# Differential cross-attention: maximum subtraction and exponential for two tiles in one operation, value products one step later

## The chip, the cores and the metric

The kernel runs on one core of one Trainium2 chip. The metric is the device time of the whole program in microseconds (us), the median of several runs. The program is one launch that computes twelve sublayers one after another; the change touches one of them.

## The reference, cut to what matters

`x` is (8, 64, 256) float32, the context is (8, 1601, 128). Twelve sublayers each add their result to `x`: cross-attention, self-attention and feed-forward, four times over. The seventh (`L2_xattn`) is a cross-attention of 16 heads of width 16 whose last 16 context rows have key and value weights of their own ("differential"); the other 1585 context rows go through this computation, for each of the 8 batches:

```
q = ln(layernorm(x) @ Wq + bq)               # 64 queries, normalised per head
k = ln(ctx @ Wk + bk);  v = ctx @ Wv + bv    # keys normalised per head
s = einsum('bhqd,bhkd->bhqk', q, k) * SCALE
p = softmax(s, axis=-1)                      # exp(s - max) / sum
out = einsum('bhqk,bhkd->bhqd', p, v)        # then @ Wo + bo, added to x
```

## The kernel before, in words

One function, `context_columns`, makes the long part of all four cross-attentions. It is called with `kind` "rms", "mask" (twice) and "dca"; the change acts on `kind == "dca"`, the differential one, alone. The scores stand transposed: context rows on the partitions, 8 heads x 64 queries = 512 columns. A *tile* is 128 context rows by 512 columns (the thirteenth of a group has 49 rows). A *group* `g` is one batch and one half of the heads: NT = 13 tiles. There are NG = 16 groups and NI = 208 tiles. Two groups make a batch `s`.

Every engine runs the same loop `for i in STEPS`, and in step `i` does its part of several tiles of different ages. The order on an engine is the order of the code in that loop; engines are held together by semaphores only. In step `i`, before the change:

- **TensorE (PE)**: scores of tile `i` (L685); value products of tile `i - VAL`, VAL = 19 (L702); in every second step the projection of one tile of a later batch to keys and values (L593); four times in 13 steps the transposes of a *quad* of finished key tiles (L604); and once per group the transposes of the running maximum `top` (L724), the spreading of the maximum `most` over the partitions (L733), the transposes of the column sums `acc` (L744) and the spreading of their inverse (L754).
- **VectorE (DVE)**: running maximum with tile `i - 1` (L956), subtraction of the maximum from tile `i - SUB`, SUB = 17 (L916), in every second step the key bias (L900) and in the others the per-head sum of squares (L906); once per group the maximum's reduction (L970), the sum's (L979) with its reciprocal (L987), and the division of the group's value products (L1003).
- **ScalarE (ACT)**: exponential of tile `i - EXP`, EXP = 18 (L834); the finished keys of a quad to `keysT` (L806); copy of the scores of tile `i` from PSUM to the ring `probs` (L860); at a group's end the copy of its value products (L816); values kept (L792) or keys squared (L799).
- **GpSimd (POOL)**: column sums of tile `i - ADD`, ADD = 20 (L1043 for a group's first tile, L1046 for the others), normalisation of the keys (L1031) in 13 of every 26 steps and its preparation, and the inverse's placing in `rest_apart` (L1057), which waits for L987.

`probs` is a ring of 22 tiles. One PSUM bank, `T_BANK`, serves in turn all the transposes that are not `most`: quads, maximum, sum, inverse. The function `turned_before(i)` names the last user before step `i`, and PE waits until that user's result has been read: for the sum until L979 is done, for the inverse until L1003 is done:

```
for name, late in (("most_ready", NT + LAG), ("sum_ready", NT + ADD), ("divided", NT + ADD + 3)):
    if due(j, late) is not None:
        return S[name], due(j, late) + 1
```

`due(i, late)` is true in step `13*g + late`. So the sum's transposes stand in PE's step 13g + 33, L979 in DVE's step 13g + 34; the inverse's spreading in PE's step 13g + 36, the division L1003 in DVE's step 13g + NT + VAL + DIVIDE = 13g + 37. The quads stand at steps of their own, which do not depend on VAL or ADD: of each group one in step 13g + 35 and one in step 13g + 38 (and two more in 13g + 29 and 13g + 31). Before a step's scores PE waits for the maximum of tile `i - 2`, DVE's maximum of tile `i` waits for ACT's copy of tile `i`, and ACT's copy of tile `i` waits until POOL has summed tile `i - 22`.

Of the kernel before, what the change touches and what calls it, by code (L numbers as in the profile page):

```python
# [8 lines left out]
ALU = mybir.AluOpType  # L9
ACT = mybir.ActivationFunctionType  # L10
# [383 lines left out]
def context_columns(nc, M, A, kind, scale, W, source, out=None):  # L394
# [3 lines left out]
    N = HG * SEQ  # L398
# [4 lines left out]
    NG = U * BATCH  # L403
    NI = NG * NT
    LAG = 1 if dca else 0
    SUB, EXP, VAL = NT + 3 + LAG, NT + 4 + LAG, NT + 5 + LAG
    RING, BANKS, KEYS = 22 if dca else 20, 2 if dca else 3, 3 if norm else 2
    V_BANKS, M_BANKS = ((3, 7), (5, 6)) if kind == "mask" else ((4,), (6,)) if dca else ((3,), (5,))
    T_BANK, X_BANK = (5, 7) if dca else (4, 6)
# [7 lines left out]
    with ExitStack() as ctx:  # L417
# [24 lines left out]
        with stage(nc, "ready", "scored", "rest_stored", "rest_loaded",  "inverted", "joined", "pool_step","by_act",  # L442
# [9 lines left out]
            def at(i):  # L452

                g, t = divmod(i, NT)
                lo, hi = tiles[t]
                return g, g // U, t, lo, hi, hi - lo

            def due(i, late):

# [3 lines left out]
            def wait_kept(engine, i):  # L463

                g, t = divmod(i, NT)
                mine = [x for x in range(NT) if (x in BY_ACT) == (t in BY_ACT)]
                engine.wait_ge(S["by_act"] if t in BY_ACT else S["by_dve"], g * len(mine) + len([x for x in mine if x <= t]))
# [102 lines left out]
            def _(pe):  # L570
# [96 lines left out]
                for i in STEPS:  # L667
# [23 lines left out]
                    if 0 <= i - VAL < NI:  # L691
                        j = i - VAL
                        g, s, t, lo, hi, m = at(j)
                        if j % SPAN == 0 and not dca:
                            pe.wait_ge(rows_in[s % 2], 16 * (s // 2 + 1))
                        if t == 0 and g >= len(V_BANKS):
                            pe.wait_ge(S["value_kept"], g + 1 - len(V_BANKS))
                        pe.wait_ge(S["exped"], j + 1)
                        if dca:
                            for b in range(4):  # L700
                                d = P * (g % U) + 32 * b
                                last = nc.tensor.matmul(M.bank[V_BANKS[g % len(V_BANKS)]][32 * b:32 * b + 32, 0:P], vals[0:m, s % 3, t, d:d + 32],  # L702
                                                        probs[0:m, j % RING, b * P:(b + 1) * P], start=t == 0,
                                                        stop=t == NT - 1)
                        else:
                            last = nc.tensor.matmul(M.bank[V_BANKS[g % len(V_BANKS)]], rows[0:m, s % 2, t, :], probs[0:m, j % RING, :],  # L706
                                                    start=t == 0, stop=t == NT - 1)
                        last.then_inc(S["valued"], 1)
# [19 lines left out]
                    if g is not None:  # L728
                        pe.wait_ge(S["most_ready"], g + 1)
                        if g >= len(M_BANKS):  # L730
                            pe.wait_ge(S["shifted"], NT * (g + 1 - len(M_BANKS)))
                        for b in range(4):
                            last = nc.tensor.transpose(M.bank[M_BANKS[g % len(M_BANKS)]][:, b * P:(b + 1) * P],  # L733
                                                       most[:, g % 2, b:b + 1].broadcast_to([P, P]), M.ident[:, :])
                        last.then_inc(S["most_spread"], 1)
# [42 lines left out]
            def _(act):  # L778
# [47 lines left out]
                for i in STEPS:  # L826
                    if kind == "mask":
                        keep_group(due(i, NT + VAL))
                    if 0 <= i - EXP < NI:
                        g, s, t, lo, hi, m = at(i - EXP)  # L830
                        x = probs[0:m, (i - EXP) % RING, :]
                        act.wait_ge(S["shifted"], i - EXP + 1)
                        bias = hidden[0:m, s, t:t + 1] if kind == "mask" else 0.0
                        nc.scalar.activation(x, x, ACT.Exp, bias=bias, scale=scale).then_inc(S["exped"], 1)  # L834
# [51 lines left out]
            def _(dve):  # L886
# [22 lines left out]
                def subtract_most(i):  # L909
                    if 0 <= i - SUB < NI:  # L910
                        g, s, t, lo, hi, m = at(i - SUB)
                        x = probs[0:m, (i - SUB) % RING, :]
                        wait_kept(dve, i - SUB)
                        if t == 0:
                            dve.wait_ge(S["most_spread"], g + 1)
                        nc.vector.tensor_tensor(x, x, M.bank[M_BANKS[g % len(M_BANKS)]][0:m, :], ALU.subtract).then_inc(S["shifted"], 1)  # L916
# [9 lines left out]
                for i in STEPS:  # L926
# [3 lines left out]
                    if 0 <= n < NI:  # L930
# [24 lines left out]
                        else:  # L955
                            last = nc.vector.tensor_tensor(halves(x), kept if norm else bank, halves(x), ALU.max)  # L956
                        last.then_inc(S["maxed"], 1)
                    if dca:
                        subtract_most(i)
                    if half_of(i - 1):  # L960
                        reduce_half(*half_of(i - 1))
                    if key_tile(i, 0):
# [52 lines left out]
            def _(pool):  # L1015
# [18 lines left out]
                for i in STEPS:  # L1034
                    if 0 <= i - ADD < NI:
                        j = i - ADD
                        g, s, t, lo, hi, m = at(j)
                        a, x = acc[0:m, g % 2, :], probs[0:m, j % RING, :]
                        pool.wait_ge(S["exped"], j + 1)
                        if t == 0:  # L1040
                            if g >= 2:
                                pool.wait_ge(S["sum_turned"], g - 1)
                            nc.gpsimd.tensor_copy(a, x).then_inc(S["summed"], 1)  # L1043
                        else:
                            pool.wait_ge(S["summed"], j)
                            nc.gpsimd.tensor_tensor(a, a, x, ALU.add).then_inc(S["summed"], 1)  # L1046
                    s = key_stats(i, 5 if dca else 3)
                    if s is not None:
                        inverse_root(s)
                    if key_scale(i):  # L1050
                        scale_keys(*key_scale(i))
                    g = due(i, NT + ADD + 2)
                    if dca and g is not None:
                        pool.wait_ge(S["inverted"], g + 1)
                        if g >= 2:
                            pool.wait_ge(S["rest_spread"], g - 1)
                        nc.gpsimd.tensor_tensor(apart[:, g % 2, :, :], rest[:, g % 2, :].unsqueeze(2).broadcast_to([P, 4, 32]),  # L1057
                                                pair[:, :].unsqueeze(1).broadcast_to([P, 4, 32]),
                                                ALU.mult).then_inc(S["rest_ready"], 1)
                    g = due(i, NT + ADD + 5)  # L1060
                    if dca and g is not None:
                        pool.wait_ge(S["divided"], g + 1)
                        x, o = part[:, g % 2, :], M.OT[:, g % U, g // U * SEQ:(g // U + 1) * SEQ]
                        step(nc.gpsimd.tensor_tensor(o, o, x[:, 0:SEQ], ALU.add))
                        nc.gpsimd.tensor_tensor(o, o, x[:, SEQ:P], ALU.add).then_inc(S["joined"], 1)
# [2119 lines left out]
```

## Time and profile before

| what | value |
|---|---|
| median of 3 runs | 3206.86 us (3204.13 to 3208.07) |
| the profiled execution, its own time | 3200.88 us |
| its span in the trace | 3199.1 us |
| the differential loop, first scores to last sum | 1974 to 2382 us of the span |
| PE busy over the whole span | 87% |

The profiled execution is 6 us below the median of the three timed runs. Times in traces are us from the span's start. Consecutive operations of one engine overlap in the records: one of 0.68 us is followed 0.60 us after its start by the next.

### The profile page before, as it was taken

How to read it: one execution, taken by the hardware profiler on the slowest of the kernel's cores; microseconds unless marked ns; L12 is line 12 of the kernel's file. 1: busy time of each engine (PE TensorE's matmuls, PEld its weight loads, DVE VectorE, ACT ScalarE, POOL GpSimd, SP SyncE). 2: the span in 40 equal slices, each digit the busy share in tenths (PEclk: the TensorE clock that was granted, in tenths of full speed). 3: DMA queues.
4: the chain of work that ended last, by engine and by line, in shares of the span. 5: the costliest groups of instructions: out<-in, count | busy, mean ns of one | idle time of the engine just before them, and what ended most of it. 6: DMA issues, size and time to landing. Idle time of an engine off the chain costs nothing. (4 is left out here: it accounts for less than half of the span.)

```text
span 3199.1 us, 35448 instructions
## 1 busy us (share of the span) xinstructions
PE 2790.5 (87%) x10690; PEld 1439.6 (45%) x10690; DVE 2230.0 (70%) x3565; ACT 1638.0 (51%) x3310; POOL 1266.4 (40%) x1120
## 2 busy tenths in 40 slices
PE   7999999999989899999990237999857899999896
PEld 3344444444546665444450123444434544445464
DVE  4688888888546543888859655898866278886343
ACT  3556555565434224666631114888743266665233
POOL 0023333335500000776747001888961057676002
PEclk9999999999989899999995667999978999999898
DMA  2100000000070101111111010000000311110401
GB/s 115 40 0 22 21 22 1 21 22 11 1 207 3 64 1 43 42 52 42 35 42 39 10 42 21 12 22 12 2 18 31 122 28 42 52 45 11 125 1 47
DMA packets 82445, 119.01 MB, mean 37 GB/s; under 512 B 20912, under 2 KB 66896, under 8 KB 81104
## 3 DMA queue, kind: packets, MB, share of 16 engines
q1 hardware_dynamic: 82256, 116.75, 11.9%
q8 instruction: 87, 1.43, 0.2%
q14 instruction: 102, 0.84, 0.1%
HBM read 115.61 MB, written 1.11 MB: 36 GB/s over the span
## 5 line engine op out<-in xcount | busy, mean ns | idle before, releaser
L1046 POOL TENSOR_TENSOR acc<-acc,probs 128x512 f32<-128x512 f32 (+2 forms) x768 | 1010.5, 1316 | 567.0 <-ACT probs L834 525.9
L706 PE MATMUL psum<-probs,ctx_rows 128*128 128x512 f32 (+1 forms) x1248 | 637.6, 593 | 3.6 <-ACT probs L834 3.5
L688 PE MATMUL psum<-QT,ctxT 128*128 128x512 f32 (+1 forms) x1248 | 633.1, 593 | 3.0 <-PEq L56 1.9
L916 DVE TENSOR_TENSOR probs<-probs,psum 128x512 f32<-128x512 f32 (+2 forms) x832 | 559.2, 676 | 7.3 <-PE psum L733 7.0
L860 ACT COPY probs<-psum 128x512 f32<-128x512 f32 (+2 forms) x624 | 362.0, 580 | 182.0 <-PE psum L688 148.7
L579 PE MATMUL psum<-wk_sb,ctxT 128*128 128x512 f32 (+1 forms) x832 | 388.0, 594 | 5.0 <-ACT ksq L783 3.8
L952 DVE SCALAR_TENSOR_TENSOR top<-psum,hidden,top 128x512 f32<-128x512 f32 (+1 forms) x384 | 287.9, 750 | 110.9 <-ACT probs L860 108.0
L706 PEld LDWEIGHTS psum<-probs,ctx_rows 128*128 128x128 f32 (+1 forms) x1248 | 235.8, 190 | 287.3 <-issue 267.1
L783 ACT ACTIVATE ksq<-psum 128x1024 f32<-128x1024 f32 (+1 forms) x208 | 212.8, 1023 | 278.0 <-PE psum L579 278.0
L834 ACT ACTIVATE probs<-probs,hidden 128x512 f32<-128x512 f32 (+1 forms) x416 | 298.9, 723 | 82.0 <-DVE probs L916 78.5
L688 PEld LDWEIGHTS psum<-QT,ctxT 128*128 128x128 f32 (+1 forms) x1248 | 218.7, 186 | 237.9 <-issue 213.5
L834 ACT ACTIVATE probs<-probs 128x512 f32<-128x512 f32 (+2 forms) x416 | 261.0, 629 | 61.5 <-DVE probs L916 58.0
L1043 POOL COPY acc<-probs 128x512 f32<-128x512 f32 x64 | 39.4, 615 | 625.7 <-ACT probs L834 625.7
L891 DVE TENSOR_REDUCE key_var<-ksq 128x8 f32<-128x1024 f32 (+1 forms) x208 | 251.9, 1211 | 16.3 <-ACT ksq L783 16.3
L579 PEld LDWEIGHTS psum<-wk_sb,ctxT 128*128 128x128 f32 (+1 forms) x832 | 153.2, 186 | 212.7 <-issue 161.7
L956 DVE TENSOR_TENSOR top<-probs,top 128x512 f32<-128x512 f32 x192 | 147.8, 770 | 98.4 <-ACT probs L856 94.0
L685 PE MATMUL psum<-QT,keysT 64*128 64x256 f32 (+1 forms) x832 | 147.3, 429 | 8.8 <-DVE top L956 6.4
L1021 POOL TENSOR_SCALAR key_aid<-key_var 128x208 f32<-128x208 f32 x16 | 7.8, 485 | 364.0 <-ACT rk L843 363.0
L956 DVE TENSOR_TENSOR top<-psum,top 128x512 f32<-128x512 f32 x192 | 130.7, 681 | 7.1 <-ACT probs L860 7.1
L593 PE MATMUL psum<-wkv,ctxT 128*128 128x512 f32 (+1 forms) x208 | 121.1, 671 | 11.3 <-ACT vals L792 8.7
L856 ACT ACTIVATE probs<-psum,rk 128x64 f32<-128x64 f32 x512 | 110.9, 332 | 0.8 <-PE psum L688 0.8
L3045 POOL TENSOR_TENSOR X<-X,z 128x256 f32<-128x256 f32 x32 | 23.3, 727 | 218.6 <-ACT z L3035 217.4
(457 smaller groups left out, 3807.5 us busy)
## 6 DMA issues: line engine op xcount, KB each, us to landing
ctx_rows<-in_ctx_rows SPq DMA_DIRECT2D x24, 832.0 KB, 4.5
ctxT<-in_ctx_T SPq DMA_DIRECT2D x24, 800.5 KB, 5.1
inverse<-inverses SPq DMA_DIRECT2D x32, 256.0 KB, 3.9
ctxT<-in_ctx_T SPq DMA_DIRECT2D x8, 792.5 KB, 4.4
wqT<-in_L_xattn_WqT SPq DMA_DIRECT2D x2, 2048.0 KB, 10.0
wo<-in_L_xattn_Wo SPq DMA_DIRECT2D x2, 2048.0 KB, 16.6
wd<-in_L_ffn_wd SPq DMA_DIRECT2D x1, 3072.0 KB, 12.3
wq_sb<-in_L_xattn_Wq SPq DMA_DIRECT2D x1, 2048.0 KB, 7.7
```

The source lines that it names most:

```text
L579: last = nc.tensor.matmul(M.bank[bank + j][0:hi - lo, :], ctxT[:, s % KEYS, lo:hi], wk[:, half * HALF + j * BANK:half * HALF + (j + 1) * B ...
L685: last = nc.tensor.matmul(M.bank[2 * (i % BANKS) + a][0:m, 0:N // 2], keysT[row, g % U, lo:hi], M.QT[row, s, q:q + HG // 2, :], start=True ...
L688: last = nc.tensor.matmul(M.bank[i % BANKS][0:m, :], key, M.QT[:, s, HG * (g % U):HG * (g % U + 1), :], start=True, stop=True)
L706: last = nc.tensor.matmul(M.bank[V_BANKS[g % len(V_BANKS)]], rows[0:m, s % 2, t, :], probs[0:m, j % RING, :], start=t == 0, stop=t == NT - 1)
L783: nc.scalar.square(ksq[0:hi - lo, v % 2, :], flat[0:hi - lo, bank * BANK:bank * BANK + HALF]).then_inc(S["squared"], 1)
L834: nc.scalar.activation(x, x, ACT.Exp, bias=bias, scale=scale).then_inc(S["exped"], 1)
L860: nc.scalar.copy(halves(probs[0:m, i % RING, :]), scores_of(i, m)).then_inc(S["by_act"], 1)
L891: nc.vector.tensor_reduce(var[0:hi - lo, s % SLOTS, t, HG * half:HG * (half + 1)], ksq[0:hi - lo, v % 2, :].rearrange("p (h d) -> p h d", ...
L916: nc.vector.tensor_tensor(x, x, M.bank[M_BANKS[g % len(M_BANKS)]][0:m, :], ALU.subtract).then_inc(S["shifted"], 1)
L952: last = nc.vector.scalar_tensor_tensor(x, bank, hidden[0:m, s, t:t + 1], x, ALU.add, ALU.max)
L956: last = nc.vector.tensor_tensor(halves(x), kept if norm else bank, halves(x), ALU.max)
L1046: nc.gpsimd.tensor_tensor(a, a, x, ALU.add).then_inc(S["summed"], 1)
```

## The change

For `dca` alone: DVE subtracts the maximum from two tiles by one operation of 1024 columns, the maximum's bank being read twice through a broadcast, and ACT takes both tiles' exponential by one operation. The pair is tiles t-1 and t of a group for t = 1, 3, ... 11, in the step of tile t; the thirteenth tile stays alone. Where the pair lies over the ring's end it stays two operations. VAL becomes NT + 7 = 20, and since ADD = VAL + LAG it becomes 21; `done(j)` counts operations in place of tiles in the waits.

```diff
-    SUB, EXP, VAL = NT + 3 + LAG, NT + 4 + LAG, NT + 5 + LAG
+    SUB, EXP, VAL = NT + 3 + LAG, NT + 4 + LAG, NT + 5 + 2 * LAG
...
+            def pair_at(j):
+                if not 0 <= j < NI:
+                    return []
+                if not dca or j % NT == NT - 1:
+                    return [j]
+                return [j - 1, j] if j % NT % 2 else []
...
+            def side_by_side(js):
+                m = min(at(j)[5] for j in js)
+                if len(js) == 2 and js[0] % RING + 1 == js[1] % RING:
+                    return [(m, probs[0:m, js[0] % RING:js[1] % RING + 1, :])]
+                return [(at(j)[5], probs[0:at(j)[5], j % RING, :].unsqueeze(1)) for j in js]
...
-                        pe.wait_ge(S["exped"], j + 1)
+                        pe.wait_ge(S["exped"], done(j))
...
+                    if dca and pair_at(i - EXP):
+                        js = pair_at(i - EXP)
+                        act.wait_ge(S["shifted"], done(js[-1]))
+                        for m, x in side_by_side(js):
+                            last = nc.scalar.activation(x, x, ACT.Exp, bias=0.0, scale=scale)
+                        last.then_inc(S["exped"], 1)
...
-                    if dca:
-                        subtract_most(i)
+                    if dca and pair_at(i - SUB):
+                        js = pair_at(i - SUB)
+                        g = js[-1] // NT
+                        wait_kept(dve, js[-1])
+                        dve.wait_ge(S["most_spread"], g + 1)
+                        for m, x in side_by_side(js):
+                            most_of = M.bank[M_BANKS[g % len(M_BANKS)]][0:m, :].unsqueeze(1).broadcast_to([m, x.shape[1], N])
+                            last = nc.vector.tensor_tensor(x, x, most_of, ALU.subtract)
+                        last.then_inc(S["shifted"], 1)
```

Of the 96 pairs 90 become one operation of 1024 columns, and 6, which lie over the ring's end, stay two of 512.

What stands where on the engines is seen best at one place. PE before, steps 85 to 88, from the sum's transposes (`acc`) to the spreading of the inverse (`rest_apart`); `kn` is a quad of keys, `QT,keysT` scores, `probs,vals` value products, `wkv,ctxT` a projection:

```order
L744 MATMUL psum<-ident,acc 128x128 x4
L685 MATMUL psum<-QT,keysT 128x256 x2
L702 MATMUL psum<-probs,vals 32x128 x4
L593 MATMUL psum<-wkv,ctxT 128x512
L685 MATMUL psum<-QT,keysT 128x256 x2
L702 MATMUL psum<-probs,vals 32x128 x4
L604 MATMUL psum<-ident,kn 128x128 x4
L685 MATMUL psum<-QT,keysT 128x256 x2
L702 MATMUL psum<-probs,vals 32x128 x4
L593 MATMUL psum<-wkv,ctxT 49x512
L754 MATMUL psum<-ident,rest_apart 32x128 x4
```

PE after the change, the same quad, with the new file's line numbers (L617 is the projection, L768 the sum, L709 scores, L726 values, L628 the quad, L778 the inverse):

```order
L617 MATMUL psum<-wkv,ctxT 128x512
L768 MATMUL psum<-ident,acc 128x128 x4
L709 MATMUL psum<-QT,keysT 128x256 x2
L726 MATMUL psum<-probs,vals 32x128 x4
L628 MATMUL psum<-ident,kn 128x128 x4
L709 MATMUL psum<-QT,keysT 128x256 x2
L726 MATMUL psum<-probs,vals 32x128 x4
L617 MATMUL psum<-wkv,ctxT 49x512
L709 MATMUL psum<-QT,keysT 128x256 x2
L726 MATMUL psum<-probs,vals 32x128 x4
L778 MATMUL psum<-ident,rest_apart 32x128 x4
```

The sum's transposes moved one step later, so that one step's scores and value products stand between them and the quad, where two steps' and a projection stood; the inverse's spreading moved one step later too.

DVE before, steps 86 to 88, around the sum's reduction L979 (`rest<-psum`):

```order
L956 TENSOR_TENSOR top<-psum,top 128x512
L916 TENSOR_TENSOR probs<-probs,psum 128x512
L900 TENSOR_TENSOR kn<-psum,krow 128x256
L979 TENSOR_REDUCE rest<-psum 128x4
L987 RECIPROCAL rest<-rest 128x4
L956 TENSOR_TENSOR top<-psum,top 128x512
L916 TENSOR_TENSOR probs<-probs,psum 128x512
L906 TENSOR_REDUCE key_var<-ksq 128x16
```

DVE after the change, the same steps (L986 is the maximum, L930 the key bias, L995 the subtraction, L936 the sum of squares, L1016 the sum's reduction):

```order
L986 TENSOR_TENSOR top<-psum,top 128x512
L930 TENSOR_TENSOR kn<-psum,krow 128x256
L986 TENSOR_TENSOR top<-psum,top 128x512
L995 TENSOR_TENSOR probs<-probs,psum 128x1024
L936 TENSOR_REDUCE key_var<-ksq 128x16
L1016 TENSOR_REDUCE rest<-psum 128x4
L1024 RECIPROCAL rest<-rest 128x4
L986 TENSOR_TENSOR top<-psum,top 128x512
```

The sum's reduction moved from the end of step 86 to the end of step 87, behind one more maximum, a pair's subtraction and a sum of squares, and the subtraction of step 86 is gone.

## Rows read from the trace of the kernel before

**Rows 1.** Windows: stretch, length, busy of each engine, granted clock, DMA share, GB/s.

```profile
2040.00:2285.00 245.00, 235.50 (x2032) 107.48 (x2034) 221.01 (x433) 209.38 (x453) 218.59 (x252) 1.00 0.04 13
```

**Rows 2.** Waits in 2040 to 2280: who waited for whom, total us, times, longest.

```profile
PE psum L754 <- ACT keysT L806: 2.4, 5, 0.5
PE psum L685 <- DVE top L956: 2.0, 10, 0.2
...
PE psum L604 <- POOL kn L1031: 1.9, 5, 0.6
PE psum L733 <- DVE probs L916: 1.9, 5, 0.5
```

**Rows 3.** Groups by shape in 2040 to 2280: count, busy us, mean ns.

```profile
L916 DVE TENSOR_TENSOR probs<-probs,psum 128x512 f32<-128x512 f32 x118 | 79.8, 677 | 0.0
L834 ACT ACTIVATE probs<-probs 128x512 f32<-128x512 f32 x118 | 74.7, 633 | 13.7 <-DVE probs L916 11.5
...
L900 DVE TENSOR_TENSOR kn<-psum,krow 128x256 f32<-128x256 f32 x60 | 25.4, 423 | 22.2 <-PE psum L593 22.2
L799 ACT ACTIVATE ksq<-kn 128x256 f32<-128x256 f32 x59 | 25.2, 427 | 0.0
...
L916 DVE TENSOR_TENSOR probs<-probs,psum 49x512 f32<-49x512 f32 x10 | 6.7, 670 | 0.0
...
L1003 DVE TENSOR_TENSOR value_part<-value_part,psum 128x128 f32<-128x128 f32 x9 | 2.5, 274 | 0.0
```

**Rows 4.** The page, costliest groups: a ScalarE square of 1024 columns.

```profile
L783 ACT ACTIVATE ksq<-psum 128x1024 f32<-128x1024 f32 (+1 forms) x208 | 212.8, 1023 | 278.0 <-PE psum L579 278.0
```

**Rows 5.** Timeline of all engines, 2126 to 2134: start, us, instruction, idle before.

```profile
2125.58 0.63 ACT L834 ACTIVATE probs<-probs 128x512 f32<-128x512 f32 x1
...
2126.12 0.38 ACT L806 ACTIVATE keysT<-psum,key_gain 128x49 f32<-128x49 f32 x1
...
2128.14 0.66 PE L744 MATMUL psum<-ident,acc 128*128 128x128 f32 x4
2128.19 0.68 DVE L916 TENSOR_TENSOR probs<-probs,psum 128x512 f32<-128x512 f32 x1
...
2128.79 0.41 DVE L906 TENSOR_REDUCE key_var<-ksq 128x16 f32<-128x256 f32 x1
...
2129.12 0.68 DVE L956 TENSOR_TENSOR top<-psum,top 128x512 f32<-128x512 f32 x1
...
2129.71 1.12 PE L593 MATMUL psum<-wkv,ctxT 128*128 128x512 f32 x2
...
2130.77 0.70 PE L685 MATMUL psum<-QT,keysT 64*128 64x256 f32 x4
2130.88 0.42 DVE L900 TENSOR_TENSOR kn<-psum,krow 128x256 f32<-128x256 f32 x1 [0.48 <-PE psum L593]
2131.22 0.68 DVE L979 TENSOR_REDUCE rest<-psum 128x4 f32<-128x512 f32 x1
2131.40 0.43 PE L702 MATMUL psum<-probs,vals 128*32 128x128 f32 x8
...
2131.95 0.66 PE L604 MATMUL psum<-ident,kn 128*128 128x128 f32 x4
```

**Rows 6.** Timeline, 2309 to 2322: the last batch's keys, POOL late.

```profile
2315.46 0.63 PE L604 MATMUL psum<-ident,kn 128*128 128x128 f32 x4 [2.73 <-POOL kn L1031]
...
2318.05 0.58 ACT L860 COPY probs<-psum 128x512 f32<-128x512 f32 x1 [1.14 <-PE psum L685]
```

**Rows 7.** Timeline, 2343 to 2380: POOL at the loop's end, and a copy of scores.

```profile
2343.56 0.57 ACT L860 COPY probs<-psum 128x512 f32<-128x512 f32 x1
...
2345.08 0.40 POOL L1057 TENSOR_TENSOR rest_apart<-rest,pair 128x128 f32<-128x128 f32 x1 [1.39 <-DVE rest L987]
...
2368.38 9.67 POOL L1046 TENSOR_TENSOR acc<-acc,probs 128x512 f32<-128x512 f32 x7
...
2378.11 1.12 PE L744 MATMUL psum<-ident,acc 128*128 128x128 f32 x4 [9.18 <-POOL acc L1046]
```

More of the change, by code:

```diff
@@ L456, in at, with pairs_done, done @@
                 return g, g // U, t, lo, hi, hi - lo
+            def pair_at(j):
[4 more added lines that the diff above has]
+                return [j - 1, j] if j % NT % 2 else []
+            def pairs_done(j):
+                g, t = divmod(j, NT)
+                return g * ((NT + 1) // 2) + t // 2 + 1
+            def done(j):
+                return pairs_done(j) if dca else j + 1
+            def side_by_side(js):
[3 more added lines that the diff above has]
+                return [(at(j)[5], probs[0:at(j)[5], j % RING, :].unsqueeze(1)) for j in js]
             def due(i, late):
@@ L730, in _ @@
                         if g >= len(M_BANKS):
-                            pe.wait_ge(S["shifted"], NT * (g + 1 - len(M_BANKS)))
+                            pe.wait_ge(S["shifted"], done(NT * (g + 1 - len(M_BANKS)) - 1))
                         for b in range(4):
@@ L828, in _ @@
                         keep_group(due(i, NT + VAL))
-                    if 0 <= i - EXP < NI:
+                    if dca and pair_at(i - EXP):
[4 more added lines that the diff above has]
+                        last.then_inc(S["exped"], 1)
+                    if not dca and 0 <= i - EXP < NI:
                         g, s, t, lo, hi, m = at(i - EXP)
@@ L1038, in _ @@
                         a, x = acc[0:m, g % 2, :], probs[0:m, j % RING, :]
-                        pool.wait_ge(S["exped"], j + 1)
+                        pool.wait_ge(S["exped"], done(j))
                         if t == 0:
```

## The prediction, made before the changed kernel ran

> **What bounds the kernel now.** The change acts on one loop, so I read the windows of that loop first [rows 1]. In 245 us of its steady part PE is busy 235.5 us (96%) at a granted clock of 1.00, DVE 221.0 (90%), POOL 218.6 (89%), ACT 209.4 (85%). All four are nearly full, so the share alone does not decide; the waits do. The chain that ended last covers only the very end of the program and says nothing of this stretch. In the list of waits for 2040 to 2280 [rows 2] PE waited for others 8.2 us in 240 (2.4 + 2.0 + 1.9 + 1.9), always half a microsecond or so at a time. The groups by shape count 118 + 10 = 128 subtractions in those 240 us [rows 3], so a step lasts 1.875 us and a batch of 26 steps 48.8 us; PE's waits are 1.65 us of a batch. **PE's own work sets the rate**, and whoever makes PE wait adds to the time; whoever gets faster beside it gives at most those 1.65 us per batch. In the timeline [rows 5] the reader is to see how little room one place has: DVE's reduction L979 starts at 2131.22 and ends at 2131.90, and PE's quad L604 starts at 2131.95, right behind it. That quad needs the bank that L979 reads.
>
> Two places are not of this kind. After about step 164 no keys are projected any more, PE's steps are short, and POOL, with a key normalisation beside each sum, is late: PE waited 2.73 us for it [rows 6]. And at the loop's end POOL alone has work: it waits for L987 until 2345.08 (1.39 us) and then works through its sums until 2378.11 [rows 7]. What follows starts after that.
>
> **The merged operations.** A subtraction of 512 columns takes 0.677 us and one of 256 columns (the key bias) 0.423 [rows 3]: 0.99 ns a column. 1024 columns make 0.677 + 0.51 = 1.19 us. On DVE the next operation starts 0.60 us after a 512-column one (2128.19 to 2128.79), 0.08 before its end [rows 5], so a pair occupies 1.11 in place of 1.20: 0.09 saved, 8 us over 90 pairs. ACT's slope is (1.023 - 0.427)/768 = 0.78 ns a column [rows 3, 4], so a pair's exponential is 0.633 + 0.40 = 1.03 us, the next starts after 0.94 in place of 2 x 0.54 (2125.58 to 2126.12) [rows 5]: 0.14 saved, 13 us over 90 pairs. Neither engine sets the rate, so I count both at nothing in the steady part; their cover is PE's work.
>
> The fixed part of an operation is what is saved. The Trainium skill ("VectorE: DVE Perf Modes", section on the trn2 errata) gives fp32 tensor_tensor as (N + 151)/0.96 ns; an estimate by it is 691 and 1224 ns, and 0.16 us saved a pair, which still lies on an engine that is not the bound. The page "Perfetto Trace Analysis" of the Trainium skill (Optimizing Scalar/DVE Operations) says that grouping helps where the engine is saturated, and that where it is not, but holds others up, breaking operations up may let work finish sooner. By that rule this change goes the wrong way; DVE here is 90% busy and PE starts right behind L979, so the trace agrees.
>
> **The sum moves next to the quad.** This is where I expect the time to go. VAL and ADD a step later shift the sum's transposes to step 13g + 34, L979 to DVE's step 13g + 35, the division L1003 to DVE's step 13g + 38. The quads stay in PE's steps 13g + 35 and 13g + 38. So PE's quad now waits for the reduction in DVE's *same* step, at that step's end, where it had a step's distance. I take each case from the point where PE is through with the projection (2130.77 in the shown place, where the next scores start), since the key bias waits for it and starts 0.11 us behind (2130.88) [rows 5]. PE's pieces there: projection 1.06 (2129.71 to 2130.77), scores 0.63 (to 2131.40), value products 0.36 and four transposes 0.59 (0.43 and 0.66 less the 0.07 by which records overlap). DVE's: bias 0.34, maximum 0.60, sum of squares 0.33, L979 0.68, division 0.28 [rows 3], a semaphore 0.05.
>
> - Even g, the quad in an odd step (steps 35, 61, 87, ...). In the shown place the sum's transposes no longer stand ahead of the projection, which ends at 2130.18. DVE: bias until 2130.63, then the maximum of tile 86, which needs ACT's copy 86. That copy stands behind the pair's exponential: subtraction 2128.19 to 2129.38, exponential from 2129.44, ACT free at 2130.38, copy (0.58) until 2130.96. So the maximum starts at 2131.0, the pair at 2131.6, the sum of squares at 2132.7, L979 ends at 2133.7. PE is ready at 2130.18 + 0.59 + 0.63 + 0.36 = 2131.76. It waits 2.0 us; 1.6 if the copy does not hold DVE up. I take 1.8.
> - Odd g, the quad in an even step, right behind a projection: 0.11 + 0.34 for the bias, L979 0.68, 0.05: 1.2 us of wait.
> - The second quad waits for the division: in even steps 0.11 + 0.34 + 0.28 + 0.05 = 0.8; in odd ones DVE needs 0.45 + 0.60 + 0.33 + 0.33 = 1.7, PE, with the inverse's spreading first, 0.36 + 0.63 + 0.36 = 1.35: 0.4.
> - Once a batch the first value product of a group waits for ACT's copy of the group before, now behind a pair: bias 0.45, maximum 0.60, pair 1.19, exponential 1.00 with its latency, small keys 0.28 (0.38 less the overlap of 0.1), copy 0.48, L816, of 128 columns like the division, 0.28 = 4.3, against PE's 4.0 (three times scores, two value products, the small quad 0.3, a projection): 0.3.
>
> Together 4.5 us a batch. Against it, two of PE's old waits go, for L754 no longer stands right behind a quad and the scores no longer meet a late maximum behind L979: (2.4 + 2.0)/4.9 = 0.9 us a batch [rows 2]. Net 3.6 us, five times until step 164: **+18 us**.
>
> **Behind step 164.** POOL waits there for L987, which comes a step later (1.5), but has one sum less ahead of its last keys (1.24): +0.3. New PE waits of this stretch vanish in the 2.73 us. Then, from step 186 on, steps lasted (2343.56 - 2318.05)/17 = 1.50 us [rows 6, 7]. Now there is a chain of two steps: maximum 0.60, pair 1.19, 0.06, exponential 0.94, copy 0.58, 0.03, then the next maximum: 3.4 us, 1.70 a step, with the single thirteenth tile 1.66. 17 x 0.16 = 2.7, and a quad waiting for L979 in step 191: +4. In the steady part the same chain, 3.4, is shorter than PE's two steps of 3.75 and hidden; beyond 3.75 it would not be.
>
> **The end.** POOL's last 33 us start at L987 of step 203, now in step 204 behind a maximum and a pair: 0.60 + 1.11, +1.9 with a little waiting. Sum: 18 + 0.3 + 4 + 1.9 = **+24 us**. The profiled execution took 3200.9 us and would take 3225; the three timed runs have their median 6 us higher, which makes 3231.
>
> Both ends of the unknown: if DVE runs ahead of my anchors (3.0 a batch) and all 1.65 of old waits go, 1.35 x 5 + 2 + 0.3 = +9. If nothing is given back, the waits are a quarter longer and the last steps lose twice as much, 5.6 x 5 + 0.3 + 8 + 1.9 = +38.
>
> **Rivals.**
>
> - *No change within 0.2% (6.4 us).* The value products get a step of room and the waits on DVE are absorbed: PE's other waits (1.65 a batch) shrink by as much as the new ones bring. For it: all four engines give and take 0.5 us everywhere. Against it: 4.5 is more than 1.65. Time 3204 to 3212. Chance 0.13.
> - *Faster.* DVE, 90% busy, is what PE waits for even now (L916, L956 [rows 2]); the 0.09 and 0.14 a pair let it run ahead, and L979 has ended when PE reaches the quad, although in the same step. Then the old waits go: -1.65 x 5 - 2.7 (the wait of [rows 6]) + 1.9 = -9: 3198. It decides at the order: DVE would have to be two microseconds ahead of PE, and the key bias, which waits for PE's projection (0.48 us in [rows 5]), keeps it from that. Chance 0.10.
> - *The pair's chain sets the rate everywhere.* ACT's keys of a full quad (about 0.66) between exponential and copy make the chain 3.4 + 0.66 = 4.1 us, over the 3.75 of two steps. If that held for all 75 pairs of the steady part: 0.35 x 75 = 26 on top of 24: 3257. For it: little room. Against it: only 4 of 26 steps have both. It decides at 3.75 us. Chance 0.12.
> - *As forecast*, +9 to +38: 3216 to 3245. Chance 0.65.
>
> **How the numbers follow.** The likeliest gives 3231. The range takes in the forecast's own and most of the case of no change below, and a part of the slow chain above: 3208 to 3247. A difference of 0.2% is about what the measurement can tell from none. Slower: 0.65 + 0.12 = 0.77; same 0.13; faster 0.10.
>
> **What would show it.** In the profile of the changed kernel: subtractions of 1.19 us and exponentials of 1.03, 90 each; a wait of PE's quad for L979's successor (`rest`) of 1 to 2 us, once a group up to step 191, and one for the division of 0.3 to 0.7; PE's busy share in the steady part down from 96% to about 90%; steps of about 2.0 us in place of 1.875 there and 1.66 behind step 186. I am wrong if PE's quads start without a wait for `rest`, or if PE waits in many steps for `top` (then it is the chain), or if the steady part is no longer than before.

## The result and the profile after

| | before | after |
|---|---|---|
| median of 4 runs | 3206.0 us (3204.1 to 3208.1) | 3252.0 us (3248.0 to 3253.1) |
| ratio, with its 95% interval | | 1.0141 (1.0123 to 1.0159) |
| span of the profiled execution | 3199.1 us | 3250.4 us |

The change costs 46 us. The forecast was +24 on the traced execution, 3231 on the median, with a range up to 3247: the direction was right, the size half of what came, and the time lies 5 us outside the range.

First the window of [rows 1], in the profile after (the length, the busy time of PE, PEld, DVE, ACT and POOL, the granted clock, DMA):

```profile
2040.00:2285.00 245.00, 216.81 (x1784) 95.59 (x1783) 192.35 (x329) 181.13 (x347) 191.70 (x222) 0.97 0.04 15
```

PE is busy 88% instead of 96%, and did 1784 matmuls in place of 2032. The groups by shape in 2040 to 2280 answer [rows 3]:

```profile
L995 DVE TENSOR_TENSOR probs<-probs,psum 128x1024 f32<-128x1024 f32 x49 | 59.2, 1208 | 0.0
L857 ACT ACTIVATE probs<-probs 128x1024 f32<-128x1024 f32 x48 | 50.8, 1059 | 20.3 <-DVE probs L995 20.3
...
L995 DVE TENSOR_TENSOR probs<-probs,psum 49x512 f32<-49x512 f32 x9 | 6.0, 669 | 0.0
L995 DVE TENSOR_TENSOR probs<-probs,psum 128x512 f32<-128x512 f32 x6 | 3.8, 676 | 0.0
```

49 pairs and 15 single tiles are 113 tiles in 240 us: a step lasts 2.12 us, where it was 1.875. The merged operations themselves are as cheap as forecast, 1.208 us and 1.059.

To compare like with like I cut the loop at two events that both kernels have: the first and the last copy of kept values (the "keys part", while PE projects keys), and the last joining of a batch's halves, which ends the "tail". After, and then before:

```profile
1939.30:2319.80 380.50, 330.70 (x2463) 143.08 (x2461) 282.17 (x500) 270.41 (x536) 261.21 (x306) 0.95 0.04 14
2319.80:2430.10 110.30, 79.52 (x771) 40.21 (x767) 68.57 (x98) 61.49 (x96) 88.08 (x94) 0.73 0.01 1
```

```profile
1939.50:2282.90 343.40, 320.50 (x2473) 141.90 (x2473) 285.03 (x567) 274.92 (x602) 261.45 (x306) 0.97 0.05 16
2282.90:2382.30 99.40, 69.43 (x759) 34.84 (x755) 69.06 (x121) 63.18 (x119) 87.38 (x95) 0.84 0.01 1
```

The keys part grew by 37.1 us and the tail by 10.9, together 48.0 of the 51.3 by which the spans differ; some 3.5 more lie behind the loop, where both kernels do the same work. PE had the same matmuls to do (2473 and 2463 records, 759 and 771), yet was busy 10.2 and 10.1 us longer, at a lower mean clock. The other part of the growth is waits. PE's waits in the keys part, which answer [rows 2], with total, times and longest:

```profile
PE psum L628 <- DVE rest L1016: 16.7, 11, 1.9
PE psum L617 <- ACT vals L816: 10.0, 16, 1.2
PE psum L757 <- DVE probs L995: 6.8, 11, 0.6
PE psum L709 <- DVE top L986: 6.1, 22, 0.7
PE psum L628 <- DVE value_part L1040: 5.3, 10, 0.7
PE psum L726 <- ACT value_part L840: 3.0, 11, 0.4
```

The same list of the kernel before, for the whole keys part:

```profile
PE psum L593 <- ACT vals L792: 8.7, 10, 1.2
PE psum L685 <- DVE top L956: 4.3, 16, 0.6
PE psum L733 <- DVE probs L916: 2.5, 6, 0.6
PE psum L754 <- ACT keysT L806: 2.4, 5, 0.5
PE psum L604 <- POOL kn L1031: 1.9, 5, 0.6
```

PE's waits add up to 48.5 us after and 20.4 before. Three kinds are new (16.7 + 5.3 + 3.0 = 25.0), two are gone (2.4 for `keysT` and 1.9 for POOL's keys, 4.3), and the others grew by 4.3 (L757), 1.8 (`top`) and 1.3 (`vals`).

The kind of place that [rows 5] shows, the quad of an even group, in the timeline (this pair lies over the ring's end and is two operations of 512 columns, 1.28 us; where it is one, of 1.21, the same wait is 1.84):

```profile
2091.06 1.28 DVE L995 TENSOR_TENSOR probs<-probs,psum 128x512 f32<-128x512 f32 x2
...
2092.26 0.41 DVE L936 TENSOR_REDUCE key_var<-ksq 128x16 f32<-128x256 f32 x1
...
2092.59 0.68 DVE L1016 TENSOR_REDUCE rest<-psum 128x4 f32<-128x512 f32 x1
...
2093.32 0.66 PE L628 MATMUL psum<-ident,kn 128*128 128x128 f32 x4 [1.90 <-DVE rest L1016]
...
2093.91 1.21 PE L709 MATMUL psum<-QT,keysT 64*128 64x256 f32 x4
```

Before, the quad started 0.05 us behind the reduction and without a wait. Now PE stands still for 1.90 us, and then something happens that I had no term for: the scores that follow take 1.21 us in place of 0.70. The windows show the granted clock of these microseconds:

```profile
2085.00:2093.00 8.00, 5.91 (x52) 2.52 (x44) 7.23 (x14) 6.38 (x14) 3.17 (x3) 1.00 0.01 2
2093.00:2098.00 5.00, 4.68 (x22) 1.66 (x22) 1.46 (x5) 2.20 (x5) 4.15 (x4) 0.66 0.00 0
2388.00:2396.00 8.00, 8.00 (x60) 3.57 (x58) 6.36 (x10) 4.34 (x7) 4.28 (x5) 0.50 0.01 2
```

The granted clock is 1.00 (the 2.4 GHz level) up to the wait and 0.66 behind it, a mixture of both levels; in 2388 to 2396 it is 0.50, the 1.2 GHz level throughout, and PE looks 100% busy at work that takes less time at 2.4 GHz. The Trainium skill ("Perfetto Trace Analysis", Matmul Optimizations) says that TensorE's power follows its utilisation and that matmuls should come back to back; by that rule a wait costs more than its own length, and at this place the trace agrees (0.70 to 1.21 us).

It does not follow every wait. The six quads of even groups in the keys part wait 1.84 to 1.90 us. Behind four of them (2037.53, 2093.32, 2203.31 and 2260.39) the granted clock of the next 5 us is 0.50 to 0.68; behind the other two (2149.19 and 2316.00) it is 1.00, and so it is behind the five quads of odd groups, which wait 1.11 or 1.12 us. One of the two without a fall:

```profile
2149.19 0.66 PE L628 MATMUL psum<-ident,kn 128*128 128x128 f32 x4 [1.84 <-DVE rest L1016]
2149.77 0.70 PE L709 MATMUL psum<-QT,keysT 64*128 64x256 f32 x4
```

The line of [rows 4] has again 1023 ns, and PE's waits for POOL's keys in the tail, 4.0 us with the 2.73 of [rows 6], are gone; a single one of 2.3 us for `rest` and two for the division (2.0) have come. Last, what answers [rows 7], POOL at the loop's end:

```profile
2392.93 0.40 POOL L1094 TENSOR_TENSOR rest_apart<-rest,pair 128x128 f32<-128x128 f32 x1 [1.87 <-DVE rest L1024]
```

```profile
2425.95 1.11 PE L768 MATMUL psum<-ident,acc 128*128 128x128 f32 x4 [8.21 <-POOL acc L1083]
```

From POOL's L1094 to the last sum's transposes it is 33.02 us, as before (33.03, [rows 7]). So all of the tail's growth lies ahead of it.

### The profile page after: what moved, and what is told of

It reads as the page before. It is cut to its first block and busy times, and to the rows that moved or that the text cites. A ratio compares the mean times of both kernels' runs of the same rounds, so it can differ in the third digit from the quotient of the medians.

```text
span 3250.4 us, 35364 instructions
## 1 busy us (share of the span) xinstructions
PE 2813.3 (87%) x10690; PEld 1447.7 (45%) x10690; DVE 2226.2 (68%) x3475; ACT 1631.8 (50%) x3220; POOL 1267.0 (39%) x1120
## 3 DMA queue, kind: packets, MB, share of 16 engines
HBM read 115.61 MB, written 1.11 MB: 36 GB/s over the span
## 5 line engine op out<-in xcount | busy, mean ns | idle before, releaser
L946 DVE TENSOR_TENSOR probs<-probs,psum 128x512 f32<-128x512 f32 (+1 forms) x624 | 419.0, 676 | 2.8 <-PE psum L757 2.6
L807 ACT ACTIVATE ksq<-psum 128x1024 f32<-128x1024 f32 (+1 forms) x208 | 212.8, 1023 | 278.0 <-PE psum L603 278.0
L986 DVE TENSOR_TENSOR top<-probs,top 128x512 f32<-128x512 f32 x192 | 147.8, 770 | 98.5 <-ACT probs L886 94.1
L709 PE MATMUL psum<-QT,keysT 64*128 64x256 f32 (+1 forms) x832 | 155.2, 449 | 11.2 <-DVE top L986 10.0
L986 DVE TENSOR_TENSOR top<-psum,top 128x512 f32<-128x512 f32 x192 | 131.2, 683 | 44.1 <-ACT probs L890 43.2
L857 ACT ACTIVATE probs<-probs 128x1024 f32<-128x1024 f32 (+2 forms) x118 | 112.1, 956 | 59.3 <-DVE probs L995 58.5
L864 ACT ACTIVATE probs<-probs 128x512 f32<-128x512 f32 (+1 forms) x208 | 129.9, 625 | 23.6 <-DVE probs L946 23.6
L617 PE MATMUL psum<-wkv,ctxT 128*128 128x512 f32 (+1 forms) x208 | 124.2, 687 | 12.0 <-ACT vals L816 10.0
L995 DVE TENSOR_TENSOR probs<-probs,psum 128x1024 f32<-128x1024 f32 (+2 forms) x118 | 126.8, 1082 | 1.3 <-PE psum L757 1.3
## 6 DMA issues: line engine op xcount, KB each, us to landing
wo<-in_L_xattn_Wo SPq DMA_DIRECT2D x2, 2048.0 KB, 16.7
```

Of the source, the lines that this page charges most:

```text
L709: last = nc.tensor.matmul(M.bank[2 * (i % BANKS) + a][0:m, 0:N // 2], keysT[row, g % U, lo:hi], M.QT[row, s, q:q + HG // 2, :], start=True ...
L807: nc.scalar.square(ksq[0:hi - lo, v % 2, :], flat[0:hi - lo, bank * BANK:bank * BANK + HALF]).then_inc(S["squared"], 1)
```

## The experiments

Times are medians, and each + is the distance from runs of the kernel before on the same chip (3202.5 to 3204.3 us; 3206.0 beside the changed kernel). The experiments ran on several chips, so those on different chips are compared by these distances. The first theory is the forecast's: the sum's reduction stands in the same step as the quad (the *order*). Its rival: the *pairs* hold things up themselves, by a chain from a maximum over the pair's subtraction, its exponential and the copy of scores to the next maximum. Half the change was undone at a time.

**e1_shift_only**: only the later step, no pairs.

```diff
-    SUB, EXP, VAL = NT + 3 + LAG, NT + 4 + LAG, NT + 5 + LAG
+    SUB, EXP, VAL = NT + 3 + LAG, NT + 4 + LAG, NT + 5 + 2 * LAG
```

> The kernel before with one edit: VAL = 20 and so ADD = 21; no pairs. Theory S (the sum's reduction and the division now fall into the same step as the quad of keys that waits for them, and TensorE's clock falls after such a wait): the quads wait for `rest` about 1.2 us each and for the division about 0.6 us each, 11 times in the part with projections, single subtractions making the first somewhat shorter than the 1.5 us of the changed kernel; with a clock that falls now and then, 3232 us, between 3225 and 3242. Theory P (the long operations of the pairs hold up the chain maximum, subtraction, exponential, copy): without pairs the time stays that of before, 3203 to 3212 us.

3224.4 us, +20.6, ratio 1.0064 (1.0045 to 1.0083). Its waits in the keys part:

```profile
PE psum L604 <- DVE rest L979: 12.8, 11, 1.2
PE psum L604 <- DVE value_part L1003: 8.3, 10, 1.0
...
PE psum L733 <- DVE probs L916: 3.7, 6, 0.6
```

The forecast's mechanism is there and costs 21 us, but that is less than half of 46; the time lies just under the expected range.

**e2_pairs_sum_back**: the changed kernel, with the sum and the division put back to their old steps.

```diff
-    ADD = VAL + LAG
+    ADD = VAL
...
-            DIVIDE = 6 if kind == "mask" else 4 + LAG
+            DIVIDE = 6 if kind == "mask" else 4
```

> The changed kernel with pairs and VAL = 20, but ADD = 20 and the division where it was (DIVIDE 4 in place of 5), so that sum, inverse and division stand in the steps of before. Theory S: the waits of the quads for `rest` and for the division go, the granted clock in the steady part returns to 1.00, and the time is that of before within 6 us: 3200 to 3212 us; the steps behind the last projection may keep 2 to 4 us of loss from the pair's chain. Theory P: the pairs are still there, 3238 to 3252 us.

3229.2 us, +25.4, ratio 1.0082 (1.0065 to 1.0098), between both theories: the pairs alone cost 25 us. PE's waits in the keys part are now others:

```profile
PE psum L778 <- ACT keysT L830: 8.9, 11, 0.9
PE psum L709 <- DVE top L986: 8.2, 21, 0.7
PE psum L757 <- DVE probs L995: 6.8, 11, 0.6
PE psum L726 <- ACT value_part L840: 3.1, 11, 0.4
```

Except for `top` they come eleven times, once a group, and `keysT`, `probs` of L757 and `value_part` stand 6.5, 4.3 and 3.1 us above the kernel before. By these counts the pair's chain does not slow every step; it runs out of room where a group changes and the thirteenth tile, the reductions and the full quad come on top.

**e3_values_late**: before, with the value products alone a step later (VAL 20, sum and division where they were).

> The kernel before with VAL = 20, ADD = 20 and the division where it was; no pairs. Only the value products move by one step. Both theories: 3203 to 3212 us; the difference to e2 is what the pairs alone cost or give: by S within 5 us, by P 30 us or more.

3204.4 us, ratio 1.0000 (0.9991 to 1.0009). The value products' own place costs nothing. With e1, e2 and the change the parts add up: keys part +18.7 (e1) and +19.1 (e2) against +37.1, tail +0.7 and +9.7 against +10.9.

**e4_pairs_only**: the changed kernel with VAL = 19 again, which also brings ADD back to 20.

> The changed kernel with VAL = 19 and ADD = 20 as before: pairs without any shift. The first tile's value products of each pair then need an exponential of ScalarE's same step. Theory S: no waits for `rest`, but TensorE waits for the pair's exponential in about 90 steps, 0.1 to 0.4 us each: 3215 to 3245 us. Theory P: no less than the changed kernel, 3250 us or more.

3265.3 us, ratio 1.0195 (1.0177 to 1.0213). The forecast's theory (3215 to 3245) missed, that of the pairs (3250 or more) held. The exponential of a pair's first tile now comes in the very step of its value products:

```profile
PE psum L726 <- ACT probs L857: 52.5, 51, 1.7
```

So the later value products are what pairs need: sum and division stand here where e2 has them, and the change costs 61 us in place of 25.

**e5, e6, e7**: what in the pairs costs it, all against e2. In e5_split_in_place both tiles stay in one step but as two operations of 512 columns that each give a signal; in e6_exp_pairs only the exponentials are merged; in e7_sub_pairs only the subtractions. The core of e5:

```diff
-                        for m, x in side_by_side(js):
-                            most_of = M.bank[M_BANKS[g % len(M_BANKS)]][0:m, :].unsqueeze(1).broadcast_to([m, x.shape[1], N])
-                            last = nc.vector.tensor_tensor(x, x, most_of, ALU.subtract)
-                        last.then_inc(S["shifted"], 1)
+                        for j in js:
+                            m = at(j)[5]
+                            x = probs[0:m, j % RING, :]
+                            nc.vector.tensor_tensor(x, x, M.bank[M_BANKS[g % len(M_BANKS)]][0:m, :], ALU.subtract).then_inc(S["shifted"], 1)
```

> e2 (pairs, with sum and division where they were) with every pair's subtraction and exponential made as two operations of 512 columns in the same place, each with its own signal. Theory C (what costs in e2 is that two tiles' work stands together between a maximum and the next copy, in order): VectorE still starts the next maximum 1.2 us after the first subtraction, ScalarE can begin the first exponential 0.5 us sooner, so e2's loss of 25 us shrinks but stays: 3212 to 3224 us. Theory W (the operation of 1024 columns, with its maximum read by broadcast, is itself what disturbs): 3201 to 3209 us.

> e2 with the subtractions as before the change, one tile per step, and only the exponentials in pairs. Theory C: the subtraction between maximum and exponential is short again (0.68 for 1.21 us) and only the exponential is long: between a third and a half of e2's loss, 3208 to 3216 us. Theory W with VectorE at fault: 3201 to 3208 us.

> e2 with only the subtractions in pairs; ScalarE makes the two exponentials in the pair's step as two operations, both behind the pair's one signal. Theory C: the chain is as long as in e2 (two exponentials occupy 1.08 us for 0.94), so the same loss or a little more: 3227 to 3236 us. A theory by which ScalarE's long operation is at fault: 3208 us or less.

e5 3217.4 us (ratio 1.0039, 1.0024 to 1.0054), e6 3211.6 (1.0024, 1.0015 to 1.0033), e7 3232.9 (1.0087, 1.007 to 1.0104). Each theory of the chain held. Two subtractions and two exponentials in one step, with a signal each, cost 13.1 us. Joining the subtractions alone costs 15.5 more (e7 against e5), since ACT then cannot begin the first exponential until both are through; with both joined it is 12.3 more (e2 against e5). The exponentials in pairs cost 7.3 alone. The Trainium skill ("Perfetto Trace Analysis", Optimizing Scalar/DVE Operations) says that where such an engine is not saturated but holds others up, breaking operations up may let work finish sooner; e5 agrees, with 12 us given back by the split.

**e8_filled**: is the longer busy time of PE a cost of its own? The changed kernel with 28 filler matmuls of 256 columns on PE ahead of the quads that wait for the sum, two or three each.

```diff
+                        if key_quad(i, 0)[2] == 0 and 35 <= i <= 165:
+                            for _ in range(3 if i % 2 else 2):
+                                nc.tensor.matmul(M.bank[V_BANKS[0]][:, P:3 * P], M.ident[:, :], wkv[:, 0:2 * P],
+                                                 start=False, stop=False)
```

> The changed kernel with matrix products that nobody reads (256 columns, float32) ahead of each quad that waits for the sum's reduction: three in odd steps, two in even ones, 22 or so in all, into columns of the value bank that nobody uses. Output unchanged. Theory K (the granted clock falls because TensorE idles there): the granted clock of the steady part goes from 0.97 to 1.00 and the time falls by up to 11 us, to 3241 to 3247 us. If the clock falls for another reason, 3250 to 3256 us.

3243.3 us, +39.0 where the changed kernel has +46.0; ratio to before 1.0119 (1.0104 to 1.0134), an interval that overlaps the changed kernel's. The traces say it more clearly. The keys part is 7.4 us shorter, although PE does more there, the clock falls behind none of these waits any more, and the part's mean is 0.97 again in place of 0.95:

```profile
1942.90:2316.00 373.10, 336.56 (x2519) 151.39 (x2517) 282.08 (x500) 270.00 (x535) 261.21 (x306) 0.97 0.04 14
```

PE's wait for the sum went from 16.7 to 3.4 us.

**e10_quads_later**: e1 with the quads moved a step later too, so that the sum and the quad stand apart again.

```diff
-    SCALE, TURN = SPAN + 5, [SPAN + 10 + a for a in (0, 3, 7, 9)]
+    SCALE, TURN = SPAN + 5, [SPAN + 10 + LAG + a for a in (0, 3, 7, 9)]
```

> e1 (only the values' and the sum's shift, 20 us slower than before) with the four quads of keys moved one step later too. Theory S: the quads have their step of distance from sum and division again, so their waits for `rest` and the division go; the transposes of the maximum now wait for ScalarE's keys in the same step, about 0.5 us each, 11 times: 3206 to 3214 us. If the shift cost by something other than the quads' place: 3220 us or more.

3209.8 us, +7.2, ratio 1.0021 (1.0012 to 1.003). Of e1's 20.6 us, 13 came back, and in the keys part no wait for the sum or the division is left. That is the order's theory by its opposite. Of the 7 us that stay, most stand in another wait, 9.6 us where e1 has 3.7: a quad that stood just ahead of the spreading of the maximum, in the same step, now stands a step later, and PE waits there for the last subtraction of a group:

```profile
PE psum L733 <- DVE probs L916: 9.6, 11, 1.4
```

**e9 and e11**: can the pairs be had for nothing? e9_exp_later gives them time: exponentials a step later (EXP 19, VAL 21), the sum ahead of the values (ADD 20), the division in its old step (DIVIDE 3). e11_later_unpaired is the kernel before with the same steps.

```diff
-    SUB, EXP, VAL = NT + 3 + LAG, NT + 4 + LAG, NT + 5 + 2 * LAG
+    SUB, EXP, VAL = NT + 3 + LAG, NT + 4 + 2 * LAG, NT + 5 + 3 * LAG
...
-    ADD = VAL + LAG
+    ADD = VAL - LAG
```

> The changed kernel with its pairs, but the exponentials one step later (EXP = 19), VAL = 21, and ADD = 20 with sum, inverse and division in the steps of before (DIVIDE 3). Theory C (the loss of the pairs is the chain maximum, subtraction, exponential, copy within two steps): ScalarE no longer waits for the pair's subtraction, since a step lies between, so e2's 25 us go: 3196 to 3209 us, and the steps behind the last projection are the first that may come out shorter than before. If the pairs cost by their bunching alone, wherever the exponential stands: 3215 us or more.

> The kernel before with the same later steps as e9 (EXP = 19, VAL = 21, ADD = 20, DIVIDE 3) and no pairs. It tells what pairs are worth once the chain has room. TensorE sets the rate, so within 4 us of before, 3200 to 3209 us, and within 5 us of e9.

e9 3221.0 us (ratio 1.006, 1.0048 to 1.0072): my expectation missed by 12 us and its rival held. e11 3203.6 (1.0003, 0.9995 to 1.0012). The same steps are free without pairs and cost 17.4 us with them. So giving the chain a step more of room took back 7 of the 25 us and no more. In e9 much of PE's waiting is for POOL:

```profile
POOL acc L1083 <- ACT probs L857: 26.7, 17, 2.1
...
PE psum L768 <- POOL acc L1083: 6.3, 5, 1.3
...
PE psum L628 <- POOL kn L1068: 5.0, 11, 0.6
...
PE psum L778 <- POOL rest_apart L1094: 3.4, 5, 0.7
```

POOL gets two tiles at once, so it waits and then comes late: 14.7 us of waits of PE, where e11 has 5.1.

**e12, e13, e14**: POOL made lighter. Every second addition is a copy of a tile in place of a sum (so the column sums are not those of the reference), in e9, e11 and e2.

```diff
-                            nc.gpsimd.tensor_tensor(a, a, x, ALU.add).then_inc(S["summed"], 1)
+                            (nc.gpsimd.tensor_copy(a, x) if dca and t % 2 else nc.gpsimd.tensor_tensor(a, a, x, ALU.add)).then_inc(S["summed"], 1)
```

> e9 with less work on GpSimd: in the differential loop the sums of the tiles with odd t (6 of 13) are left out, a copy (0.6 us) stands in place of the addition (1.27 us), so that the column sums, and with them the output, are not the reference's. Theory G (in e9 the pairs' exponentials come late and two at a time, GpSimd waits for them, 37 us in the steady part, is late afterwards, and TensorE waits for it): GpSimd catches up, TensorE's waits for GpSimd go, and e12 is within 5 us of e13, where e9 was 17 us over e11. If the pairs cost on another way: e12 stays 12 us or more over e13.

> The control: e11 (unpaired, the same steps) with the same additions left out. The steady part is TensorE's and stays; the last 27 us of the loop, which are GpSimd's, get shorter by 10 additions, 6 us; the part behind the last projection where TensorE waited for GpSimd by some more: 3185 to 3200 us.

> e2 with the same additions left out. There TensorE waits for VectorE and ScalarE, not for GpSimd, so by theory C the loss against the unpaired kernel stays near 25 us: 3207 to 3224 us, 18 us or more over e13. By theory G for e2 as well, within 5 us of e13.

e12 3202.8 us, e13 3186.6, e14 3223.9, beside 3203.4 before (ratios 0.9995, 0.9943 and 1.0061; intervals 0.9986 to 1.0004, 0.9928 to 0.9958, 1.0043 to 1.0078). PE's waits for POOL fell from 14.7 to 3.0 us in e12's keys part, yet pairs still cost 16.2 us there (e12 - e13) against 17.4: POOL as the whole cause has fallen. By parts: the keys part's price of the pairs fell from 14.2 us (e9 - e11) to 8.0, and in the tail it rose from 2.1 to 8.7, where PE was busy 7.4 us longer at a clock of 0.82 against 0.92. What makes up the 8.0 us of the keys part, of which 6.3 are waits of PE spread over several releasers, I did not settle. e14 lies 37.3 us over e13, whose steps are e9's, and at the upper end of what was expected: 19.0 of them in the keys part, as much as e2's 19.1, so that POOL has no part in e2's loss there, and 19.1 in the tail, where e2 lost 9.7. Why pairs cost more in the tail once POOL has less to do is open.

No version that computes the reference beats the kernel before; e3 and e11 equal it.

## Why the prediction missed, by its own steps

| term | forecast | measured |
|---|---|---|
| new waits of PE in the keys part | +22.5 | +25.0 |
| old waits gone | -4.5 | -4.3 |
| other waits of PE there (L757 4.3, `top` 1.8, `vals` 1.3) | 0, hidden | +7.4 |
| PE busy longer there, lower clock | none | +10.2 |
| behind step 164, until 186 | +0.3 | +2.2 |
| steps 186 to 203 | +4 | +7.0 |
| the end | +1.9 | +1.8 |

The measured column adds to 49.3, 1.3 above the 48.0 of the two stretches, as waits and busy time are not all of a window. The last three rows are lengths: the tail is cut at the copies of tiles 186 and 203 and at L1094. That -4.5 and -4.3 agree is luck in half: the forecast took away L754's waits (2.4, they went) and those for `top` (2.0, they grew); what went beside L754's were the 1.9 for POOL's keys.

- *The stall of the quad for L979's successor: right.* 1.8 and 1.2 us were forecast, 1.5 on average. Measured: 16.7 us in 11 waits, 1.52 each, 1.90 at the shown even group. One of an odd group, and the two kinds of division wait:

```profile
2122.05 0.66 PE L628 MATMUL psum<-ident,kn 128*128 128x128 f32 x4 [1.11 <-DVE rest L1016]
```

```profile
2101.50 0.66 PE L628 MATMUL psum<-ident,kn 128*128 128x128 f32 x4 [0.71 <-DVE value_part L1040]
...
2127.37 0.66 PE L628 MATMUL psum<-ident,kn 128*128 128x128 f32 x4 [0.36 <-DVE value_part L1040]
```

  0.8 and 0.4 were forecast; the average is 0.53. Working out the stall from anchors in one timeline was good to a tenth.
- *The first value product: right in size, wrong in count.* I had 0.3 us once a batch; it is 0.27 us in every group, 3.0 us in all. There are also 11 groups in this part, not 10.
- *"The same chain, 3.4, is shorter than PE's two steps of 3.75 and hidden": this step failed.* By e2 the pairs alone cost 25 us, 19.1 of them in the keys part, where I had put at most the value product's 1.5. A mean step says nothing of the steps at a group's change. That the chain's length within two steps is all of it is not shown: with a step more of room (e9) pairs still cost 17.4 us, of which POOL explains a part. My third rival had 0.35 us a pair by this chain; e2's 19.1 us over 75 pairs are 0.25. The price was nearer to it than to my forecast, but by the waits it is paid once a group and not at every pair.
- *The chain's own length: right.* At the end of the loop it is bare. DVE's maxima, the pair, ACT's exponential and copy:

```profile
2386.80 0.69 DVE L986 TENSOR_TENSOR top<-psum,top 128x512 f32<-128x512 f32 x1 [1.28 <-ACT probs L890]
...
2387.41 1.21 DVE L995 TENSOR_TENSOR probs<-probs,psum 128x1024 f32<-128x1024 f32 x1
...
2388.65 1.06 ACT L857 ACTIVATE probs<-probs 128x1024 f32<-128x1024 f32 x1 [1.23 <-DVE probs L995]
...
2389.62 0.57 ACT L890 COPY probs<-psum 128x512 f32<-128x512 f32 x1
...
2390.22 0.69 DVE L986 TENSOR_TENSOR top<-psum,top 128x512 f32<-128x512 f32 x1 [0.99 <-ACT probs L890]
```

  From maximum to maximum 3.42 us, forecast 3.4.
- *But 1.66 us a step behind 186 was too little: this step failed too.* The copies of tiles 186 and 203 start at 2357.11 and 2389.62: 1.91 us a step, where it was 1.50. In the pair ahead of the one shown a small `keysT` of 0.37 us stands between exponential and copy, and the chain is 3.70; and at a group's change the last subtraction, of 49 rows, holds PE's L757, its scores, the copy and the next maximum. I had priced the group's change as cheaper than a pair; it is dearer: the three steps from the maximum at 2377.43 to that at 2383.10 take 1.89 us each. In this stretch PE was also busy 2.5 us longer, at a clock of 0.86 against 0.97; how the 7.0 us divide between chain and clock was not measured.
- *TensorE's clock: a term that was missing.* PE was busy 10.2 us longer in the keys part and 10.1 in the tail. This is not one price to be added once: e1 and e2 alone show PE busy only 0.9 and 1.7 us longer in the keys part, with waits 19.0 and 17.7 longer; the two together have 28.1 of waits and 10.2 of busy time. That their sum in time, 37.8, is nearly the whole's 37.1 is therefore in part chance: in e8, without the falls of the clock, the keys part is only 29.7 us above the kernel before. So about 7 us of the changed kernel's time hang on the idle gaps themselves. How much of the 10.1 in the tail lies on the path is open. It is likely a small part: in e8 PE is busy 6.7 us less there than in the changed kernel (72.9 against 79.5), at a clock of 0.80 against 0.73, and the tail is only 1.7 us shorter.
- *The end: right*, 1.8 against 1.9 (2389.62 to 2392.93 is 3.31 us, where 2343.56 to 2345.08 was 1.52).
- *The rivals on the other side* had no part in it: the 0.15 us a pair saved on DVE (2 x 677 - 1208 = 146 ns by the groups) bought nothing. The Trainium skill ("VectorE: DVE Perf Modes", trn2 errata) has the formula by which 1224 ns was estimated, (1024 + 151)/0.96; the trace shows 1208.
- *The steady rate.* 88% busy and 2.12 us a step, forecast 90% and 2.0.

## What to carry to other kernels

Merging two operations saves the fixed part of one and makes its first half's user wait for the second half: where no engine has spare room, price the chain through the merged operation at the busiest step (a group's change), not against the mean step. When a shift brings a shared buffer's reader and its next writer into one step, follow both from a common anchor in the timeline; that gave the stall to a tenth. And where new waits appear on TensorE, look whether the granted clock falls behind them. Here it did behind four of the eleven waits for the sum, at a price of about 7 us by e8; in e1, with 19.0 us more of waits, each of about 1.2 us or less, PE was busy only 0.9 us longer. TensorE's busy time is read with the granted clock beside it before it is called work.

## What the runs showed of the hardware

- A wait of 1.90 us of TensorE was followed by a stretch at a granted clock of 0.66: scores of 1.21 us instead of 0.70, a projection of 1.91 us instead of 1.06. The same happened behind three of five waits of 1.84 us in the keys part, and behind none of its five of 1.1 us.
- With 28 filler matmuls in such waits the clock did not fall and the keys part was 7.4 us shorter.
- VectorE reads an fp32 PSUM bank twice through a broadcast operand at the price of one long operation: 1208 ns for 1024 columns, against 677 for 512 [rows 3]. ScalarE's exponential takes 1059 ns for 1024 columns, against 633 for 512 [rows 3].
